# A two-layer attention kernel: the second layer's row tiles are taken in pairs, with one maximum over two PSUM banks

## The edit

- `row_ps` has three banks instead of two, and the separate bank `proj_ps` is gone: the projection and layer 0's values go to `turn_ps`, and waits for that bank are moved accordingly.
- A graph row tile is no longer computed by itself. At even tiles, `row_pair` computes two (256 queries) into banks 1 and 2: two matmuls over 128 rows, then two over 64 rows each, one on array rows 0 to 63 and one on array rows 64 to 127, in different banks. VectorE takes one maximum over both banks (1024 elements a partition, two results).
- Layer 0 alone uses banks 0 and 1 in turn, and beside the graph layer bank 0.
- The copies `q1a` and `q1b` of the scaled image go from VectorE to ScalarE.
- The first four graph row tiles of an image come at the end of `graph_last`, and the others, the copies and the values in `graph_fill` have step tables of their own.
- `image_scales` is cut in five parts that are put between other work of VectorE.

```diff
+    ROW1_AT = {}
+    for row in range(PER, 32):
+        ROW1_AT.setdefault(13 * (row - PER) // 14, []).append(row)
...
-        row_ps = psum("row_ps", [P, 2, GROUP], F32)
+        row_ps = psum("row_ps", [P, 3, GROUP], F32)
...
-        proj_ps = psum("proj_ps", [P, GROUP], F32)
-
-        theta_ps, phi_ps, v0_ps = col_ps[:, 0, :], acc_ps[0], proj_ps
+
+        theta_ps, phi_ps, v0_ps = col_ps[:, 0, :], acc_ps[0], turn_ps
...
-            return row_ps[:, (layer + i) % 2 if two else layer, :]
+            if layer == 1:
+                return row_ps[:, 1 + i % 2, :]
+            return row_ps[:, i % 2 if two else 0, :]
...
+            def row_pair(b, g, kt, i):
+
+                if kt == 0 and i == 0:
+                    pe.wait_ge(q1b_cleared, group_no(b, g) + 1)
+                    pe.sem_inc(y_seen, 1)
+                pe.wait_ge(row_free[1], tile0(b, 1, g) + kt * PER + i + 2)
+                at = g * GROUP + i * P
+                keys = bass.ds(kt * GROUP, GROUP)
+                for n in range(2):
+                    pe.matmul(row_ps[:, 1 + n, :], q1a[:, bass.ds(at + n * P, P)], k1a[:, keys],
+                              start=True, stop=False)
+                pe.matmul(row_ps[:, 1, :], q1b[0:C, bass.ds(at, P)], k1b[0:C, keys], start=False, stop=True)
+                pe.matmul(row_ps[:, 2, :], k1a[C:P, bass.ds(at + P, P)], q1a[C:P, keys],
+                          start=False, stop=True).then_inc(row_ready[1], 2)
...
+                if layer == 1:
+                    if i % 2 == 0:
+                        row_pair(b, g, kt, i)
+                    return
...
-                    pe.matmul(ps, q1a[:, queries], k1a[:, keys], start=True, stop=False)
-                    mm = pe.matmul(ps, q1b[0:R1, queries], k1b[0:R1, keys],
-                                   start=False, stop=True)
...
             def row_max(b, layer, g, kt, i, two=False):
+                if layer == 1:
+                    if i % 2 == 0:
+                        v.wait_ge(row_ready[1], tile0(b, 1, g) + kt * PER + i + 2)
+                        v.tensor_reduce(max_part[1][:, i:i + 2, kt], row_ps[:, 1:3, :], AX_X, ALU.max)\
+                            .then_inc(row_free[1], 2)
+                    return
...
# ScalarE, x1_hi; VectorE's x1_copies is gone
+                act.activation(q1a[0:C, cols], x1[0:C, cols], ACT.Copy, scale=by[0:C])
+                act.activation(q1b[0:C, cols], x1[0:C, cols], ACT.Copy, scale=by[0:C])\
+                    .then_inc(x1_copies_ready, 1)
...
# TensorE, the end of graph_last (VectorE has row_max in the same place, and no x1_copies)
+                        first_end(0, f, k, k < BC,
+                                  lambda: turn_maxima_0(f, 0, v32_ready[0], group_no(f + 1, 0)))
+                        if k >= BC:
+                            rows1(e, k - BC, False)
...
# graph_fill
-                    for row in ROW_AT.get(u - 2, ()):
+                    if u == 0 and f is None:
+                        for row in range(PER):
+                            rows1(e, row, True)
+                    for row in ROW1_AT.get(u, ()):
                         rows1(e, row, two_rows)
...
# VectorE, pair_slot: the parts of image_scales
                             if (kt, c) == (6, 2):
-                                image_scales(e + 1)
-                                scale_bias(e + 1)
-                for layer, k in PAIR_END:
+                                image_scales(e + 1, 0)
+                            if (kt, c) == (6, 3):
+                                image_scales(e + 1, 1)
+                for n, (layer, k) in enumerate(PAIR_END):
+                    if s == NG - 2 and more and n < 3:
+                        image_scales(e + 1, 2 + n)
+                    if s == NG - 2 and more and n == 3:
+                        scale_bias(e + 1)
```

More of the change, by code:

```diff
@@ L83, in non_local_then_graph @@
         ROW_AT.setdefault(13 * row // 16, []).append(row)
+    ROW1_AT = {}
+    for row in range(PER, 32):
+        ROW1_AT.setdefault(13 * (row - PER) // 14, []).append(row)
+    TILE1 = [13 * (PER * tile - PER) // 14 for tile in range(8)]
+    X1_HI_AT = {max(TILE1[tile] - 6, 0): tile for tile in range(2, 8)}
+    X1_LO_AT = {TILE1[tile] - 3: tile for tile in range(2, 8)}
+    VALUES1_AT = {TILE1[tile] + 2 if tile else 0: tile for tile in range(8)}
     GRAPH_FIRST = {29: 0, 30: 1, 32: 2, 33: 3}
@@ L335, in _, with row_tile @@
         def _(pe):
-            def row_tile(b, layer, g, kt, i, two=False):
-                if layer == 1 and kt == 0 and i == 0:
+            def row_pair(b, g, kt, i):
+                if kt == 0 and i == 0:
                     pe.wait_ge(q1b_cleared, group_no(b, g) + 1)
                     pe.sem_inc(y_seen, 1)
+                pe.wait_ge(row_free[1], tile0(b, 1, g) + kt * PER + i + 2)
[7 more added lines that the diff above has]
+                          start=False, stop=True).then_inc(row_ready[1], 2)
+            def row_tile(b, layer, g, kt, i, two=False):
+                if layer == 1:
+                    if i % 2 == 0:
+                        row_pair(b, g, kt, i)
+                    return
                 pe.wait_ge(row_free[layer], tile0(b, layer, g) + kt * PER + i + (1 if two else 2))
@@ L345, in row_tile @@
                 keys = bass.ds(kt * GROUP, GROUP)
[L346 to L349, removed]
-                    pe.matmul(ps, q1a[:, queries], k1a[:, keys], start=True, stop=False)
-                    mm = pe.matmul(ps, q1b[0:R1, queries], k1b[0:R1, keys],
-                                   start=False, stop=True)
-                mm.then_inc(row_ready[layer], 1)
+                pe.matmul(ps, q0[0:S0, queries], k0[0:S0, keys], start=True, stop=True)\
+                    .then_inc(row_ready[0], 1)
             def row_bank(b, g, t, two=False):
@@ L494, in project_out @@
                 pe.wait_ge(x1_ready, group_no(b, g) + 1)
-                pe.matmul(proj_ps[:, :], w_out[:, :], y_t[:, :], start=True, stop=True)\
+                pe.matmul(turn_ps[:, :], w_out[:, :], y_t[:, :], start=True, stop=True)\
                     .then_inc(proj_psum_ready, 1)
@@ L611, in fill_alone @@
                 for k in range(PER + BC):
-                    first_end(0, e, k, True, lambda: turn_maxima_0(e, 0, peak_all_ready, e + 1))
+                    first_end(0, e, k, True, lambda: turn_maxima_0(e, 0, v32_ready[0], group_no(e + 1, 0)))
             def fill0(e, u):
@@ L635, in solo_slot_0 @@
                         if (kt, c) == (6, 0) and g == NG - 1:
-                            turn_peak(b + 1, yt_free[0], before + 1)
+                            turn_peak(b + 1, x1_ready, before + 1)
                 for _, k in SOLO_END[0]:
                     if g > 0:
-                        end_step(0, b, g, k, True, lambda: turn_maxima_0(b, g + 1, yt_free[0], before + 1))
+                        end_step(0, b, g, k, True, lambda: turn_maxima_0(b, g + 1, x1_ready, before + 1))
                     else:
@@ L675, in pair_slot @@
                         if (kt, c) == (5, 3) and last:
-                            turn_peak(e + 1, yt_free[0], n0 + 2)
+                            turn_peak(e + 1, x1_ready, n0 + 2)
                 for layer, k in PAIR_END:
@@ L682, in pair_slot @@
                     else:
-                        end_step(1, b, s, k, False, lambda: turn_maxima_1(b, s + 1, yt_free[0], n0 + 2))
+                        end_step(1, b, s, k, False, lambda: turn_maxima_1(b, s + 1, x1_ready, n0 + 2))
             def graph_last(b, e, f):
@@ L700, in graph_last @@
                         project_out(e, g)
-                    if u == 7 and b is not None:
-                        turn_rows(1, b, g - 1, yt_free[0], group_no(e, g) + 2)
+                    if u == 6 and b is not None:
+                        turn_rows(1, b, g - 1, x1_ready, group_no(e, g) + 2)
+                    if u == 9 and b is not None:
+                        pe.wait_ge(yt_free[1], group_no(b, g) + 1)
                     if f is not None:
@@ L720, in beside @@
                 def beside(u):
-                    for row in ROW_AT.get(u - 2, ()):
+                    if u == 0 and f is None:
+                        for row in range(PER):
+                            rows1(e, row, True)
+                    for row in ROW1_AT.get(u, ()):
                         rows1(e, row, two_rows)
-                    if u - 4 in TILE_AT:
-                        project_values(1, e, TILE_AT[u - 4])
+                    if u in VALUES1_AT:
+                        project_values(1, e, VALUES1_AT[u])
                     if u == 7 and b is not None:
@@ L954, in graph_fill @@
                             end_step(0, f, 0, u - NC + PER)
[L955 to L958, removed]
+                    if u in X1_HI_AT:
+                        x1_hi(e, X1_HI_AT[u])
+                    if u - 2 in VALUES1_AT:
+                        values32(e, VALUES1_AT[u - 2])
                     if u in GRAPH_FIRST:
```

(44 more changed lines are left out.)

## What the kernel has to compute

```python
# layer 0: a non-local block with 32 inner channels, and attention to a bank mb of 256 entries
g_x, theta_x, phi_x = conv1x1(x, g_w, g_b), conv1x1(x, theta_w, theta_b), conv1x1(x, phi_w, phi_b)
f = einsum('bcn,bcm->bnm', theta_x, phi_x)              # 4096 x 4096 logits, 32 channels
y = einsum('bnm,bcm->bcn', softmax(f, -1), g_x)
f1 = einsum('bcn,ck->bnk', phi_x, mb)
y1 = einsum('bnk,ck->bcn', softmax(f1 * 32 ** -0.5, -1), mb)
x = conv1x1(y, W_w, W_b) + x + conv1x1(y1, Wz1_w, Wz1_b)

# layer 1, "graph": the image against itself, 64 channels
g = x.reshape(B, 64, 4096).transpose(0, 2, 1)
f = einsum('bic,bcj->bij', g, x.reshape(B, 64, 4096))
out = (softmax(f, -1) @ (g @ weight)).transpose(0, 2, 1).reshape(x.shape) + x
```

## The kernel as it stood

| | before |
|---|---|
| time, median of 3 (lowest to highest) | 5641.13 us (5631.88 to 5641.24) |
| the profiled execution: time, span | 5646.7 us, 5644.9 us |
| TensorE (PE) busy | 5045.6 us, 89% |
| VectorE (DVE) busy | 4612.8 us, 82% |
| ScalarE (ACT) busy | 3421.9 us, 61% |
| GpSimd (POOL) busy | 3438.3 us, 61% |
| mean granted TensorE clock | 0.938 of full speed |
| chain that ended last | PE 64%, DVE 29%, ACT 2%, POOL 2%, issue 2% |

### Its profile

One profiled execution on the slowest core, in us unless ns is written; L12 is line 12 of the kernel. 1 busy time (PEld: TensorE's weight loads), 2 busy tenths in 40 slices (PEclk: granted clock), 3 DMA queues, 4 the chain that ended last, 5 costly groups with the idle time before them and its releaser, 6 DMA issues.

```text
span 5644.9 us, 131416 instructions
## 1 busy us (share of the span) xinstructions
PE 5045.6 (89%) x54408; PEld 3008.3 (53%) x54408; DVE 4612.8 (82%) x7816; ACT 3421.9 (61%) x5185; POOL 3438.3 (61%) x3054
## 2 busy tenths in 40 slices
PE   5877999879998799978999789997899979999899
PEld 2333656536655466644556446564566635566466
DVE  7877999679986799868988689886899868987676
ACT  4565666646666566665666556665566655666455
POOL 4665666656666566666666566665666665666434
PEclk8987999989999899998999899997999989999899
DMA  0000000000000000000000000000000000000000
GB/s 20 11 7 1 8 7 7 5 2 8 7 7 5 4 6 7 7 5 4 9 7 5 5 4 9 7 7 3 3 9 7 7 3 2 3 4 3 3 5 5
DMA packets 17187, 34.25 MB, mean 6 GB/s; under 512 B 3600, under 2 KB 4304, under 8 KB 16592
## 3 DMA queue, kind: packets, MB, share of 16 engines
q1 hardware_dynamic: 16592, 25.85, 1.6%
HBM read 17.45 MB, written 8.39 MB: 5 GB/s over the span
## 4 chain that ended last, share of the span: by engine, by line
PE 64%; DVE 29%; issue 2%; ACT 2%; POOL 2%; SPq 0%; DMA 0%; DVEq 0%; POOLq 0%; ACTq 0%
PE acc_ps L401 16%; DVE max_part L1212 12%; PE row_ps L350 7%; PE row_ps L347 7%; PE row_ps L351 7%; PE col_ps L374 6%; PE col_ps L375 6%; DVE w_rest L1244 6%; PE col_ps L371 5%; PE acc_ps L406 2%; PE acc_ps L405 2%; POOL w_rest L983 2%; DVE max_cols L1234 2%; DVE v L1207 1%; DVE neg_max L1217 1%
## 5 line engine op out<-in xcount | busy, mean ns | idle before, releaser
L983 POOL TENSOR_TENSOR w_rest<-w_exp 128x512 f16<-128x512 f32 x2672 | 3033.3, 1148 | 1995.3 <-ACT w_exp L775 1969.3
L775 ACT ACTIVATE w_exp<-col_ps,scales 128x512 f32<-128x512 f32 x4096 | 2813.6, 687 | 1939.2 <-PE col_ps L375 1201.9
L1212 DVE TENSOR_REDUCE max_part<-row_ps 128x1 f32<-128x512 f32 x4096 | 2743.8, 684 | 818.7 <-PE row_ps L351 454.5
L401 PE MATMUL acc_ps<-v,w_exp 128*128 128x65 f16 (+1 forms) x14336 | 1741.3, 209 | 172.5 <-DVE w_rest L1244 118.7
L401 PE MATMUL acc_ps<-v,w_rest 128*128 128x65 f16 (+1 forms) x14336 | 1727.1, 208 | 0.0
L401 PEld LDWEIGHTS acc_ps<-v,w_exp 128*128 128x128 bf16 x14336 | 1256.6, 100 | 821.6 <-DVE w_rest L1244 241.6
L401 PEld LDWEIGHTS acc_ps<-v,w_rest 128*128 128x128 f16 x14336 | 1212.3, 100 | 446.5 <-issue 43.4
L1244 DVE TENSOR_TENSOR w_rest<-w_exp 128x512 f16<-128x512 f32 x1424 | 1170.1, 825 | 87.7 <-ACT w_exp L775 87.2
L347 PE MATMUL row_ps<-k,q 96*128 96x512 f16 x2048 | 834.8, 411 | 131.4 <-DVE max_part L1212 113.4
L350 PE MATMUL row_ps<-k1a,q1a 128*128 128x512 f16 x2048 | 810.6, 396 | 90.9 <-DVE max_part L1212 82.8
L371 PE MATMUL col_ps<-q,k 98*128 98x512 f16 x2048 | 819.8, 400 | 2.5 <-ACT w_exp L775 2.5
(11 more groups left out here) (157 smaller groups left out, 4714.4 us busy)
## 6 DMA issues: line engine op xcount, KB each, us to landing
x_sb<-x_dram SPq DMA_DIRECT2D x128, 128.0 KB, 2.8
out_dram<-out_sb SPq DMA_DIRECT2D x64, 128.0 KB, 2.4
w_stat<-wstat_dram SPq DMA_DIRECT2D x1, 192.0 KB, 2.5
w_proj<-weights_dram SPq DMA_DIRECT2D x1, 144.0 KB, 2.8
bank<-bank_dram SPq DMA_DIRECT2D x1, 128.0 KB, 2.2
g_bias<-g_bias_dram SPq DMA_DIRECT2D x1, 64.0 KB, 2.0
ident<-ident_dram SPq DMA_DIRECT2D x1, 64.0 KB, 2.1
w_out<-out_w_dram SPq DMA_DIRECT2D x1, 32.0 KB, 2.2
```

Of the source, the lines that this page charges most:

```text
L401: mm = pe.matmul(at, part, values, start=opens, stop=last, skip_group_check=True)
L775: act.activation(w_exp[layer][:, t % PER, :], col_bank_of(layer, t, two_cols(b, layer, g)), ACT.Exp, scale=by).then_inc(exp_ready[layer], 1)
L983: pool.tensor_tensor(w_rest[layer][:, c, :], w_exp[layer][:, c, :], upper(exp_upper[layer], c, 0, GROUP), ALU.subtract)\
L1212: v.tensor_reduce(max_part[layer][:, i, kt:kt + 1], row_bank_of(layer, i, two), AX_X, ALU.max)\
```

## Expected

TensorE was taken to set the pace in paired slots, with VectorE's late answer offsetting the saved matmuls: slots unchanged, last image about 55 us more, transitions some 20 us back, giving 5670 us, range 5560 to 5775 us.

## On the chip

Run time went up by 5.1%.

The changed kernel takes 5923.63 us (median, 5915.1 to 5933.03) against 5639.22 us for the kernel before in the same comparison: a ratio of 1.0507, 95% interval 1.0486 to 1.0529, so 284 us slower.

The account below looks back on a forecast made before the run.

Parts of the forecast that it names:

- The mechanism and the direction: VectorE takes the maximum before the next split, so the pair makes its answer late; slower by over 0.2%: chance 0.55.
- the chain from the pair's first matmul to the split chunk: Graph layer pair: 0.43 + 0.42 until the maximum starts, 1.15 for two banks, 0.68 for the split, 2.7 us.
- I take the paired slots as unchanged, within 100 us: In the 49 paired slots, little of the matmul saving arrives because VectorE answers late; change within 100 us.
- the waits: Paired slots: TensorE waits a little for the split chunk, then again for layer 0's bank and split; no size given.
- The saving that stood against these waits: Overlapping 64-row halves: a pair takes three matmuls instead of four, 0.21 us less, up to 145 us over 49 paired slots.
- 2.65 us of TensorE's other work until the weighing: In a paired slot, TensorE has about 2.65 us of other work before it weighs the split chunk.
- The last image: Graph layer alone: two steps go from 2.68 to 3.2 us, 0.5 us more for some 112 pairs, about 55 us.
- The transitions: Between images: some 20 us given back, as VectorE loses the copies and the scale chain is spread.

## Afterwards

### Why the prediction was wrong

The changed kernel took 284 us more, where some 30 us more were forecast. The main cause is that the paired row tiles come with one long maximum that VectorE takes ahead of the split of the next chunk: VectorE idles until the whole pair is there, everything behind the maximum comes late, and TensorE waits for the splits of both layers. With the same matmuls and the same maximum over two banks, and only the graph layer's split put ahead of the maximum, the kernel took 5662.85 us instead of 5923.63 us, 261 us less. With the maximum taken again as two, one bank each, it took 5672.8 us. With no half-array matmuls at all, but pairs and the long maximum, it was slower still, 6040.26 us, so the half-array matmuls are not the cause.

- **The mechanism and the direction were right.** The prediction said that VectorE's answer comes late because it takes the maximum first, and named the chain from the pair's first matmul to the split chunk as 0.43 + 0.42 + 1.15 + 0.68 = 2.7 us. The trace after has 0.53 + 0.50 + 1.14 + 0.74 = 2.91 us. The two-bank maximum was sized well; the halves started 0.10 us later than taken, the maximum 0.08 us later after them, and 0.06 us lie between split and weighing.
- **The step that failed is "I take the paired slots as unchanged, within 100 us".** They lost 226 us, 4.6 us in each of 49 (75.0 to 79.6 us). The prediction had named the waits, for the split, then for layer 0's bank and split queued behind, and gave them no size. In the quiet part of a slot two steps went from about 4.05 us to 4.21 us, and where VectorE splits for both layers to 4.61 us: 0.7 us in four steps, seven times a slot, is 4.9 us. Most of this stands in the second kind of wait: in the 0.56 us that such a pair with two splits loses, 0.40 us stand ahead of layer 0's weighing, 0.13 us ahead of layer 0's row tile and 0.03 us ahead of the graph layer's weighing.
- **The saving that stood against these waits did not arrive at all.** The prediction let a pair take the time of three matmuls, 0.21 us less per pair and up to 145 us in the paired slots, and expected little of it to be left. (It took 14 pairs a slot; the trace after has 16 in most.) The halves do run side by side: with them put one after the other on the same array rows the kernel took 6174.37 us, 251 us more. But a 64-row matmul among whole-array ones starts 0.31 us after its neighbour and holds up the next for 0.32 us, instead of 0.21 to 0.22 us. The pair took 0.85 us, no less than four matmuls. The prediction did not have this cost. Its 2.65 us of TensorE's other work until the weighing, for which it showed no row, was 2.88 us in the trace after. The Trainium skill, page "TensorEngine Tiling (Array Packing)", section "Key Properties", says that a change of tiling mode drains TensorE. The trace fits that: about 0.1 us is lost ahead of the 64-row matmuls and about 0.1 us behind them, and none between two of them, which start 0.22 us apart on the same rows. That the drain is what takes this time was not shown by a run.
- **The last image: right in kind, too small.** Predicted were 0.5 us more per pair from a loop of 3.2 us, about 55 us. The loop measured 3.39 us instead of 2.68 us, 0.7 us more; a group took 54.7 or 55.7 us instead of 43.9 us, and with the fill ahead of them, which lost 23 us, the stage lost 90 us.
- **The transitions gave more than the 20 us said**, 45 us in the changed kernel. With single row tiles, whose second matmul has 66 rows as before, and all else of the change kept, the kernel took 5507.07 us, 138 us less than the kernel before. So the 284 us are a loss of 417 us by the pairing and a gain of about 135 us by the rest.
- **What stays open.** With the split ahead of the maximum, 156 us of the 417 remain, 94 us of them in the paired slots. In that run TensorE's row tiles of layer 0 wait longer for their one bank (212.7 us in 294 waits of the matmul against 84.6 us in 156 with single tiles), which would fit 1.2 us of maximum ahead of layer 0's. With two maxima of one bank each, 166 us remain too, though no maximum is long; there TensorE waits longer for the two banks of the next pair (66.0 us in 255 waits of the matmul, 19.0 us in 20 in the changed kernel). What the burst of four matmuls ahead of the column tile costs by itself was not separated by a run either.

### What to carry to other kernels

When two operations on an in-order engine are joined, add up the loop through it anew: the join delays all that stands behind it in its program, here by far more than the 0.08 us to 0.14 us that it spares, and an operation that needs nothing from the joined one belongs ahead of it. A saving on one engine arrives only where that engine sets the pace; read it from the start-to-start times of the loop, not from busy time, which fell on VectorE while the kernel got slower. An experiment that undoes a part should put back every size of the old one: single tiles with 64 instead of 66 rows took 5872.57 us, and with 66 rows 5507.07 us.

### What the runs showed of the hardware

- A matmul over 64 rows (operands on array rows 0 to 63) between matmuls over 128 rows started 0.31 us after the one ahead of it and 0.32 us before the next one; with 66 rows it was 0.21 and 0.22 us. With 2048 such tiles the kernel took 5872.57 us instead of 5507.07 us, 0.18 us more a tile. Fewer rows were dearer.
- Two 64-row matmuls on array rows 0 to 63 and 64 to 127, into different banks, started within 0.01 us of each other; on the same rows they started 0.22 us apart.
- A maximum over 128 x 1024 elements in two banks took 1.225 us, one over 128 x 512 took 0.684 us: joining spared 0.14 us by these lengths, and 0.08 us from start to start (1.14 us against twice 0.61 us).
